# Moving GpSimd's join, VectorE's halving and the relu of c1 within the chunks of a two-layer cross network on eight cores

## The chip, the cores and the metric

The kernel runs on the 8 cores of one Trainium2 chip. Each core takes 128 of the 1024 rows of the batch, and no core waits for another. A time is the device time of the slowest core in microseconds (us). The comparison with the kernel before gives a ratio with a 95% interval.

## The reference, cut to what matters

Every row has 32 categorical fields. Each field's id picks a vector of 32 numbers from its table. Two layers of a cross network follow, then sums over the embedding axis and a small tower of three matrix products.

```python
e = jnp.stack([tbl_0[ids[:, 0]], ..., tbl_31[ids[:, 31]]], axis=1)   # (1024, 32, 32)
x0 = prev = e
for W in (filter_0, filter_1):
    z = jnp.einsum('bhd,bmd->bhmd', x0, prev).reshape(b, h * m, d)
    cur = jax.nn.relu(jnp.einsum('bpd,pn->bnd', z, W[0]))            # n = 128
    prev = cur
    outs.append(cur)
z = jnp.sum(jnp.concatenate(outs, axis=1), axis=-1)
h = relu(concat([z, dense_ctx]) @ W_top1 + b_top1); h = relu(h @ W_top2 + b_top2); y = h @ W_top3
```

The first layer's result is called c0 in the kernel, the second's c1. The change is about the last steps of c1 and of its sum over the embedding axis.

## The kernel before

A core cuts its 128 rows into 8 chunks of 16 rows. A chunk has 4 blocks of 128 lines, a line being one row of the batch at one place of the embedding axis. For the second layer, TensorE multiplies c0 of a block with a group of four fields' filters and writes the 128x512 result to one bank of a ring of 6 PSUM banks (`fill`, three matmuls L857 to L859, since each factor is split into a high and a low fp32r part). A chunk has 32 such banks, numbered 0 to 31. Each bank has to be scaled by the lines' own embedding values and summed over the fields. The string OWNER says who takes a bank from the ring:

- VectorE ("D") multiplies and adds four slices into `acc_dve` (`mac`, L655).
- ScalarE ("A") scales four slices (`scale`, L493). The first bank of a block starts the accumulators; the later ones go to `acc_pool` or to one of six buffers (`scaled_t`, and `w_raw` for the sixth), and GpSimd adds the buffers into `acc_pool` (`add`).

A whole chunk (0 to 6) has seven additions, 0 to 6, of two banks each: the banks 7 and 9, 10 and 12, 14 and 15, 17 and 19, 21 and 23, 25 and 27, 29 and 30. Additions 0 to 3 and 6 are DMAs that accumulate (L368), 4 and 5 are GpSimd's own (L370). Even additions go to blocks 0 and 1, odd ones to blocks 2 and 3, so each waits until the one two before it has landed (`wait_added(at - 2)`, in `add`).

The end of a chunk's c1 is done inside the next chunk, in these steps:

1. VectorE adds the two halves of `acc_pool` (`halve`, L668), after a given bank of the next chunk.
2. GpSimd adds `acc_dve` (part 0 of `finish`, L377, which waits for the halving) and then the two remaining parts into `c1` (part 1, L383). The two together are called the join. They stand in GpSimd's queue behind a given addition of the next chunk.
3. ScalarE makes the high part of relu(c1) (`relu_c1`, L427), VectorE the low part (`low_z1`, L661), each after a given bank.
4. TensorE sums both over the embedding axis with two matmuls (`add_z1`, L804 and L806), after a given bank.

Every engine works its own queue in order. The numbers at the top of the file fix where a step stands: POOL_FINISH for the join in chunks 1 to 6, DVE_HALVE, ACT_Z1, DVE_Z1 and PE_Z1 for the others. The last chunk, 7, has its own numbers (LAST_...).

Meanwhile the first layer of a later chunk is prepared. GpSimd gathers embedding rows (L338), one gather behind each of the additions 0 to 3 in chunks 0 to 4. When the fourth gather of a chunk has landed, SyncE writes them to scratch (L297) and loads them back in the shapes that the products need: seven loads of 256 KB, L310, L312 and L317, called the loads here. They run during the next chunk. VectorE multiplies (L599, L618), and the low parts are taken (L605, `lo_16` L624).

Of the kernel before, what the change touches and what calls it, by code (L numbers as in the profile page):

```python
# [71 lines left out]
OWNER_LAST = "AAADADAD" "ADADADAD" "AAADDAAD" "ADAADADD"  # L72


PE_TILE, PE_16, PE_Z1, PE_ECOL = (14, 16, 18, 20), 22, 28, 30
ACT_HI, ACT_16, ACT_ECOL, ACT_C0, ACT_KEEP, ACT_Z1 = (5, 7, 8, 11), 12, 31, 23, 27, 21
DVE_PROD, DVE_P16, DVE_LO, DVE_LO16 = (3, 5, 6, 8), 9, (10, 12, 13, 15), 16
DVE_HALVE, DVE_C0, DVE_Z0, DVE_Z1 = 15, 24, 29, 22
FIRST_LATE = 4
DMA_ADDS = (0, 1, 2, 3, 6)  # L80
POOL_GATHER = (0, 1, 2, 3)
POOL_FINISH, LAST_POOL_FINISH = (1, 1), (2, 3)

POOL_LO = [(0, 2), (0, 2)] + [()] * LAST

# [950 lines left out]
```

## Time and profile before

| | |
|---|---|
| median of 3 runs | 253.56 us (253.22 to 253.7) |
| the profiled execution | 254.89 us |
| its span on the slowest core, core 7 | 252.8 us |
| spans of the eight cores | 247.6 to 252.8 us |
| busy on core 7 | TensorE 93%, VectorE 89%, ScalarE 80%, GpSimd 62% |

The profiled execution took 2.1 us more than its slowest core's span. Busy time is a mean over stages: the start (to some 25 us), the whole chunks (to some 212 us, about 26.5 us each) and the last chunk with the tower. A matmul's record is longer than the distance to the next one, since matmuls overlap; the distance of starts, 0.23 us for one of 512 columns, is what counts.

### The profile page before, as it was taken

Reading aid. Unit: us, or ns where it says so; the run is one execution under the profiler, and the core shown is the slowest. Engines: PE = TensorE matmul, PEld = TensorE weight load, DVE = VectorE, ACT = ScalarE, POOL = GpSimd, SP = SyncE. Lnnn points to the kernel's source line nnn. Section 1 sums busy time; section 2 is a strip of 40 time slices with the busy share of each in tenths; the row PEclk is TensorE's granted clock in tenths of the full one; section 3 lists DMA queues with packets and bytes.
Section 4 is the critical chain, followed back from the end, with each engine's and each line's share of the span. In section 5 each row is a group of like instructions: output and inputs, shape, how many; then the busy total and the mean of one; then the engine's idle time right before and its main releaser. Section 6 shows DMA issues by size and latency. Waiting matters only on the chain. (4 is left out here: it accounts for less than half of the span.)

```text
span 252.8 us, 3849 instructions; the slowest of 8 cores (247.6 to 252.8 us)
## 1 busy us (share of the span) xinstructions
PE 235.9 (93%) x1021; PEld 185.2 (73%) x1021; DVE 223.8 (89%) x602; ACT 201.8 (80%) x679; POOL 155.6 (62%) x119
## 2 busy tenths in 40 slices
PE   7599979999999699999999999999999999986696
PEld 6377757888878588786878787877778887864485
DVE  1568999979998999989998999899989997599981
ACT  3357989899799597989799979999799989976601
POOL 4734765653783658684788378835663576788900
PEclk9979999999999979999999999999999999999999
DMA  5346957964975396829864985579554537800000
GB/s 121 71 86 179 263 126 146 233 186 90 191 213 124 76 236 133 193 50 222 187 137 104 212 191 128 110 178 234 128 104 83 83 71 162 239 0 0 0 3 0
DMA packets 19417, 33.45 MB, mean 132 GB/s; under 512 B 2242, under 2 KB 8900, under 8 KB 19396
## 3 DMA queue, kind: packets, MB, share of 16 engines
q0 software_dynamic: 7856, 15.21, 34.4%
q1 hardware_dynamic: 11396, 17.41, 23.0%
q10 hardware_dynamic: 144, 0.59, 0.9%
q8 instruction: 8, 0.13, 0.2%
q14 instruction: 13, 0.11, 0.1%
HBM read 17.61 MB, written 0.92 MB: 73 GB/s over the span
## 5 line engine op out<-in xcount | busy, mean ns | idle before, releaser
L655 DVE SCALAR_TENSOR_TENSOR acc_dve<-ring,ecol,acc_dve 128x128 f32<-128x128 f32 x448 | 122.7, 342 | 7.8 <-ACT acc_pool L493 4.3
L857 PE MATMUL ring<-f1l,c0h 128*128 128x512 f32 x256 | 103.2, 403 | 6.7 <-DVE acc_dve L655 4.4
L859 PE MATMUL ring<-f1h,c0l 128*128 128x512 f32 x256 | 101.5, 397 | 0.0
L858 PE MATMUL ring<-f1h,c0h 128*128 128x512 f32 x256 | 101.4, 396 | 0.0
L493 ACT ACTIVATE scaled_t<-ring,ecol 128x128 f32<-128x128 f32 x322 | 92.7, 418 | 8.5 <-PE ring L859 8.1
L857 PEld LDWEIGHTS ring<-f1l,c0h 128*128 128x128 f32 x256 | 48.4, 189 | 22.9 <-DVE acc_dve L655 7.5
L859 PEld LDWEIGHTS ring<-f1h,c0l 128*128 128x128 f32 x256 | 48.4, 189 | 11.2
L858 PEld LDWEIGHTS ring<-f1h,c0h 128*128 128x128 f32 x256 | 48.5, 189 | 10.3
L368 POOL DMA_DIRECT2D acc_pool<-scaled_t x30 | 31.1, 1045 | 32.0 <-ACT scaled_t L493 29.7
L370 POOL TENSOR_TENSOR acc_pool<-acc_pool,scaled_t 128x1024 f32<-128x1024 f32 (+2 forms) x23 | 41.7, 1814 | 11.8 <-DMA acc_pool<-scaled_t 9.0
L493 ACT ACTIVATE acc_pool<-ring,ecol 128x128 f32<-128x128 f32 x128 | 41.4, 398 | 3.1 <-PE ring L859 3.1
L338 POOL DMA_INDIRECT emb<-in_table,table_row x32 | 34.8, 1088 | 8.1 <-issue 7.5
L377 POOL TENSOR_TENSOR acc_pool<-acc_pool,acc_dve 128x1024 f32<-128x1024 f32 x7 | 18.6, 2663 | 11.6 <-DVE acc_pool L668 11.6
L449 ACT ACTIVATE hi<-prod 128x512 fp32r<-128x512 f32 (+1 forms) x36 | 21.4, 614 | 5.0 <-DVE prod L599 4.8
L599 DVE TENSOR_TENSOR prod<-eshift,e 128x512 f32<-128x512 f32 x28 | 25.3, 923 | 0.0
L493 ACT ACTIVATE acc_dve<-ring,ecol 128x128 f32<-128x128 f32 x64 | 20.6, 385 | 4.3 <-PE ring L859 3.7
L605 DVE TENSOR_TENSOR lo<-prod,hi 128x512 fp32r<-128x512 f32 (+1 forms) x32 | 20.9, 659 | 0.1
L493 ACT ACTIVATE w_raw<-ring,ecol 128x128 f32<-128x128 f32 x62 | 18.0, 393 | 3.3 <-PE ring L859 3.1
L370 POOL TENSOR_TENSOR acc_pool<-acc_pool,w_raw 128x1024 f32<-128x1024 f32 (+2 forms) x5 | 9.4, 1885 | 6.7 <-DMA acc_pool<-scaled_t 6.5
L832 PE MATMUL acc<-hi,f0l 128*128 128x512 f32 (+1 forms) x32 | 12.5, 394 | 0.4 <-ACT hi L449 0.4
L838 PE MATMUL acc<-lo,f0h 128*128 128x512 f32 (+1 forms) x32 | 12.2, 395 | 0.6 <-DVE lo L605 0.6
L624 DVE TENSOR_TENSOR x<-p,x 32x512 fp32r<-32x512 f32 (+1 forms) x9 | 12.0, 1329 | 0.3
(118 smaller groups left out, 210.7 us busy)
## 6 DMA issues: line engine op xcount, KB each, us to landing
acc_pool<-scaled_t POOLq DMA_DIRECT2D x18, 512.0 KB, 5.6
eshift<-scratch SPq DMA_DIRECT2D x28, 256.0 KB, 5.4
e<-scratch SPq DMA_DIRECT2D x21, 256.0 KB, 4.6
acc_pool<-scaled_t POOLq DMA_DIRECT2D x12, 256.0 KB, 8.3
w_raw<-in_w SPq DMA_DIRECT2D x8, 256.0 KB, 5.4
acc_pool<-w_raw POOLq DMA_DIRECT2D x3, 512.0 KB, 5.4
scratch<-emb SPq DMA_DIRECT2D x14, 64.0 KB
w_raw<-in_wt SPq DMA_DIRECT2D x1, 768.0 KB
```

The lines of the kernel that those rows point to most:

```text
L338: nc.gpsimd.indirect_dma_start(emb[:, c, j * D:(j + 1) * D], None, table, bass.IndirectOffsetOnAxis(ap=table_row[:, c, j:j + 1], axis=0)). ...
L368: nc.gpsimd.dma_start(s, more, accum_op=ALU.add).then_inc(dma_added[at % SUMS], 16)
L370: nc.gpsimd.tensor_tensor(s, s, more, ALU.add).then_inc(pool_added, 1)
L377: nc.gpsimd.tensor_tensor(s[:, :, 0:2], s[:, :, 0:2], acc_dve[:, c % 2], ALU.add).then_inc(joined, 1)
L449: nc.scalar.activation(hi[:, item, cols], prod[:, item, cols], ACT.Copy).then_inc(hi_ready, 1)
L493: one = nc.scalar.activation(into, ring[:, bank, x * N:(x + 1) * N], ACT.Copy, scale=ecol[:, c, k * F + h + x:k * F + h + x + 1])
L599: nc.vector.tensor_tensor(prod[:, item, cols], spread, e4[:, c % 2, cols], ALU.mult).then_inc(prod_ready, 1)
L605: nc.vector.tensor_tensor(lo[:, item, cols], prod[:, item, cols], hi[:, item, cols].bitcast(F32), ALU.subtract).then_inc(lo_ready, 1)
L655: nc.vector.scalar_tensor_tensor(out=acc, in0=t, scalar=e, in1=acc, op0=ALU.mult, op1=ALU.add).then_inc(mac_done, 1)
L857: pe.matmul(o, ch, f1l[:, h:h + HPB], start=True, stop=False)
L858: pe.matmul(o, ch, f1h[:, h:h + HPB], start=False, stop=False)
L859: pe.matmul(o, cl, f1h[:, h:h + HPB], start=False, stop=True).then_inc(filled, 1)
```

## The change

Five numbers of the tables change, and no instruction is added or removed. In chunks 1 to 6 the join moves from behind addition 1 to behind addition 3, the halving from bank 15 to 17, the high part of relu(c1) from bank 21 to 25, the low part from 22 to 26, and the sum's matmuls from bank 28 to 29.

```diff
-PE_TILE, PE_16, PE_Z1, PE_ECOL = (14, 16, 18, 20), 22, 28, 30
-ACT_HI, ACT_16, ACT_ECOL, ACT_C0, ACT_KEEP, ACT_Z1 = (5, 7, 8, 11), 12, 31, 23, 27, 21
+PE_TILE, PE_16, PE_Z1, PE_ECOL = (14, 16, 18, 20), 22, 29, 30
+ACT_HI, ACT_16, ACT_ECOL, ACT_C0, ACT_KEEP, ACT_Z1 = (5, 7, 8, 11), 12, 31, 23, 27, 25
-DVE_HALVE, DVE_C0, DVE_Z0, DVE_Z1 = 15, 24, 29, 22
+DVE_HALVE, DVE_C0, DVE_Z0, DVE_Z1 = 17, 24, 29, 26
-POOL_FINISH, LAST_POOL_FINISH = (1, 1), (2, 3)
+POOL_FINISH, LAST_POOL_FINISH = (3, 3), (2, 3)
```

GpSimd's queue in chunk 4, from addition 1 on, with what each instruction waits for; before:

```order
L368 DMA acc_pool<-w_raw 128x2x256 [waits scaled]
L377 TENSOR_TENSOR acc_pool<-acc_pool,acc_dve 128x4x256 [waits halved,mac_done]
L383 TENSOR_TENSOR c<-acc_pool 128x512 [waits z1_ready,joined]
L338 DMA emb<-in_table,table_row 128x32
L368 DMA acc_pool<-scaled_t 128x1024 [waits dma_added4,scaled]
L338 DMA emb<-in_table,table_row 128x32
L368 DMA acc_pool<-scaled_t 128x1024 [waits dma_added5,scaled]
L338 DMA emb<-in_table,table_row 128x32
L370 TENSOR_TENSOR acc_pool<-acc_pool,scaled_t 128x1024 [waits dma_added0,scaled]
```

and with the change:

```order
L368 DMA acc_pool<-w_raw 128x2x256 [waits scaled]
L338 DMA emb<-in_table,table_row 128x32
L368 DMA acc_pool<-scaled_t 128x1024 [waits dma_added4,scaled]
L338 DMA emb<-in_table,table_row 128x32
L368 DMA acc_pool<-scaled_t 128x1024 [waits dma_added5,scaled]
L377 TENSOR_TENSOR acc_pool<-acc_pool,acc_dve 128x4x256 [waits halved,mac_done]
L383 TENSOR_TENSOR c<-acc_pool 128x512 [waits z1_ready,joined]
L338 DMA emb<-in_table,table_row 128x32
L370 TENSOR_TENSOR acc_pool<-acc_pool,scaled_t 128x1024 [waits dma_added0,scaled]
```

The join (L377, L383) now stands behind additions 2 and 3. Those two wait for the landing of additions 0 and 1 (`dma_added4` and `dma_added5` here).

VectorE's queue in chunk 4, from the low part of bank 13 to bank 29 (L655 is the multiply-add, four to a bank; L630 makes c0's low part); before:

```order
L605 TENSOR_TENSOR lo<-prod,hi 128x512
L668 TENSOR_TENSOR acc_pool<-acc_pool 128x4x256
L605 TENSOR_TENSOR lo<-prod,hi 128x512
L655 SCALAR_TENSOR_TENSOR acc_dve<-ring,ecol,acc_dve 128x128 x4
L624 TENSOR_TENSOR x<-p,x 32x512
L655 SCALAR_TENSOR_TENSOR acc_dve<-ring,ecol,acc_dve 128x128 x12
L661 SCALAR_TENSOR_TENSOR z1l<-c,z1h 128x512
L655 SCALAR_TENSOR_TENSOR acc_dve<-ring,ecol,acc_dve 128x128 x4
L630 SCALAR_TENSOR_TENSOR c0l<-acc,c0h 128x512
L655 SCALAR_TENSOR_TENSOR acc_dve<-ring,ecol,acc_dve 128x128 x8
L636 TENSOR_REDUCE zsum<-c 128x16
```

and with the change:

```order
L605 TENSOR_TENSOR lo<-prod,hi 128x512 x2
L655 SCALAR_TENSOR_TENSOR acc_dve<-ring,ecol,acc_dve 128x128 x4
L624 TENSOR_TENSOR x<-p,x 32x512
L668 TENSOR_TENSOR acc_pool<-acc_pool 128x4x256
L655 SCALAR_TENSOR_TENSOR acc_dve<-ring,ecol,acc_dve 128x128 x16
L630 SCALAR_TENSOR_TENSOR c0l<-acc,c0h 128x512
L655 SCALAR_TENSOR_TENSOR acc_dve<-ring,ecol,acc_dve 128x128 x4
L661 SCALAR_TENSOR_TENSOR z1l<-c,z1h 128x512
L655 SCALAR_TENSOR_TENSOR acc_dve<-ring,ecol,acc_dve 128x128 x4
L636 TENSOR_REDUCE zsum<-c 128x16
```

The halving (L668) has moved behind the low part of the 16th shift (L624), and the low part of relu(c1) (L661) behind c0's low part and two more banks.

## Rows read from the trace of the kernel before

**Rows 1.** Windows view of chunk 4 (stretch: us, busy PE, PEld, DVE, ACT, POOL).
```profile
133.00:160.00 27.00, 27.00 (x117) 21.12 (x116) 26.23 (x73) 24.57 (x86) 18.62 (x13) 1.00 0.73 160
```
**Rows 2.** Timeline of GpSimd, chunk 4: start us, us, what, [idle before <-releaser].
```profile
145.93 1.23 POOL L368 DMA_DIRECT2D acc_pool<-w_raw  x1
148.76 2.71 POOL L377 TENSOR_TENSOR acc_pool<-acc_pool,acc_dve 128x1024 f32<-128x1024 f32 x1 [1.60 <-DVE acc_pool L668]
```
**Rows 3.** Line L368 in a window of chunk 4's addition 1 alone: issue to landing.
```profile
DMA to landing us min/median/max: 10.4/10.4/10.4
```
**Rows 4.** Timeline of TensorE, chunk 4: the sum's two matmuls.
```profile
156.83 0.40 PE L804 MATMUL misc<-z1h,rounded 128*28 128x512 f32 x1
157.06 0.39 PE L806 MATMUL misc<-z1l,rounded 128*28 128x512 f32 x1
```
**Rows 5.** Chunk 5: addition 1's landing (line L368, as above), GpSimd's additions 1 and 3.
```profile
DMA to landing us min/median/max: 9.7/9.7/9.7
...
172.47 1.17 POOL L368 DMA_DIRECT2D acc_pool<-scaled_t  x1 [1.39 <-ACT scaled_t L493]
...
182.75 0.84 POOL L368 DMA_DIRECT2D acc_pool<-scaled_t  x1 [2.12 <-DMA acc_pool<-scaled_t]
```
**Rows 6.** Last chunk: VectorE's halving, and the join's two parts on GpSimd (timelines).
```profile
220.83 1.23 DVE L668 TENSOR_TENSOR acc_pool<-acc_pool 128x1024 f32<-128x1024 f32 x1 [2.12 <-DMA acc_pool<-scaled_t]
...
222.20 2.38 POOL L377 TENSOR_TENSOR acc_pool<-acc_pool,acc_dve 128x1024 f32<-128x1024 f32 x1 [2.34 <-DVE acc_pool L668]
...
225.80 1.30 POOL L383 TENSOR_TENSOR c<-acc_pool 128x512 f32<-128x512 f32 x1
```
**Rows 7.** Timelines of ScalarE and VectorE: L427 and L661 of chunk 4, L624 of chunks 4 and 0.
```profile
153.22 0.63 ACT L427 ACTIVATE z1h<-c 128x512 fp32r<-128x512 f32 x1 [0.40 <-POOL c L383]
...
155.16 0.68 DVE L661 SCALAR_TENSOR_TENSOR z1l<-c,z1h 128x512 fp32r<-128x512 f32 x1
...
150.28 1.75 DVE L624 TENSOR_TENSOR x<-p,x 32x512 fp32r<-32x512 f32 x1
...
44.02 0.68 DVE L624 TENSOR_TENSOR x<-p,x 32x512 fp32r<-32x512 f32 x1
```
**Rows 8.** Chunk 1, core 7: addition 1 (line L368), its landing; TensorE's sum (timeline).
```profile
L368 POOL DMA_DIRECT2D acc_pool<-scaled_t x1: 1230/1230/1230, 63.2 to 63.2; - x1
...
DMA to landing us min/median/max: 8.2/8.2/8.2
...
74.11 0.39 PE L804 MATMUL misc<-z1h,rounded 128*28 128x512 f32 x1
```
**Rows 9.** The same of core 5, with that core's span.
```profile
core 5 of [0, 1, 2, 3, 4, 5, 6, 7], span 247.8 us
...
L368 POOL DMA_DIRECT2D acc_pool<-scaled_t x1: 1227/1227/1227, 62.1 to 62.1; - x1
...
DMA to landing us min/median/max: 10.3/10.3/10.3
...
72.96 0.39 PE L804 MATMUL misc<-z1h,rounded 128*28 128x512 f32 x1
```
**Rows 10.** Chunk 3's fourth gather (GpSimd), and the loads' first issue in chunk 4 (SyncE).
```profile
131.70 1.08 POOL L338 DMA_INDIRECT emb<-in_table,table_row  x1 [0.27 <-issue]
...
139.52 0.57 SPq L310 DMA_DIRECT2D e<-scratch  x1
```
**Rows 11.** Chunk 6's addition 1 (line L368): issue to landing; no loads run in that chunk.
```profile
DMA to landing us min/median/max: 3.6/3.6/3.6
```
**Rows 12.** Chunk 2: VectorE's products, TensorE's wait; the page's granted clocks (40 slices of 6.32 us).
```profile
81.23 4.95 DVE L599 TENSOR_TENSOR prod<-eshift,e 128x512 f32<-128x512 f32 x2
...
87.27 0.50 PE L857 MATMUL ring<-f1l,c0h 128*128 128x512 f32 x1 [1.98 <-DVE acc_dve L655]
...
PEclk9979999999999979999999999999999999999999
```
**Rows 13.** Last chunk: TensorE's sum (timeline).
```profile
232.62 0.42 PE L804 MATMUL misc<-z1h,rounded 128*28 128x512 f32 x1 [2.21 <-DVE z1l L661]
```

## The prediction
> **What bounds the kernel now.** I read the page first, then windows of one whole chunk, then the timeline of each engine in that chunk, and last the landings of the accumulating DMAs. In chunk 4 TensorE is busy for 27.00 us of 27.00 [rows 1]: in a whole chunk it sets the pace, and a step on another engine matters only once TensorE waits for it. GpSimd's timeline shows the part that moves: the DMA of addition 1 goes out at 145.93, and the join starts 1.60 us after GpSimd fell idle, as soon as VectorE has halved [rows 2]. The reader should see that the join does not wait for that DMA. It lands only 10.4 us after its issue [rows 3], at 156.3, long after the join. TensorE takes c1's sum at 156.83 [rows 4].
>
> **What the change puts ahead of the join.** Nothing is added; the order is. GpSimd's queue now has additions 2 and 3 ahead of the join. Addition 3 waits for addition 1's landing, so the join does too. Before, that wait stood behind the join and mostly ran out while the join worked; in chunk 5 it still shows as 2.12 us [rows 5].
>
> From that landing to TensorE's sum the chain is now serial:
> - Landing to the start of addition 3: chunk 5's addition 1 landed at 172.47 + 9.7 = 182.2, and addition 3 started at 182.75 [rows 5]: 0.55 us.
> - Issue of addition 3: 0.84 [rows 5], and up to 1.2 for others of its kind [rows 2]; I take 0.9.
> - The join: 2.38 + 1.30 [rows 6]. In chunk 4 L377 took 2.71 [rows 2]; the 0.3 more stay in the range.
> - High part 0.63, low part 0.68 [rows 7], and the hand-overs between engines: from the halving to the join, at 222.06 and 222.20, it took 0.14 [rows 6]. I allow 0.2 in all.
>
> Together 0.55 + 0.9 + 3.68 + 1.31 + 0.2 = 6.6 us.
>
> TensorE wants the sum one bank later than before: three matmuls 0.23 apart [rows 4], or 0.69 us. In chunk 4 that is 156.83 + 0.69 = 157.5, while the chain ends at 156.3 + 6.6 = 162.9. The stall would be 5.4 us. VectorE, whose low part stands ahead of the multiply-adds of banks 28 and 31, and ScalarE, whose high part stands ahead of banks 27, 29 and 30, stand still with it, so the ring is not emptied meanwhile either.
>
> **Chunk 1** has nothing of the change ahead of its addition 1, so its stall is read directly. Core 7: 63.2 + 8.2 + 6.6 = 78.0 against 74.11 + 0.69 = 74.8 [rows 8], 3.2 us. Core 5: 62.1 + 10.3 + 6.6 = 79.0 against 73.65 [rows 9], 5.3 us.
>
> **Chunks 2 to 5** shift against their own loads. With t for issue to landing of addition 1, the stall is t + 6.6 - (157.5 - 145.9) = t - 5.0. The loads follow the fourth gather by 139.52 - 131.70 = 7.8 us [rows 10]. That gather comes behind the join, 0.55 + 0.9 + 3.7 = 5.1 us after the landing, so the next loads begin t + 12.9 us after addition 1's issue. The next addition 1 is issued 172.47 - 145.93 = 26.5 us after this one [rows 2, 5], plus the stall, so t + 21.5. The loads thus begin 8.6 us ahead of it, where now it is 145.93 - 139.52 = 6.4. How much does that shorten t? From the loads' first issue to the landing it is 16.8 us in chunk 4 (156.3 - 139.5). If the landing keeps to the loads, t becomes 16.8 - 8.6 = 8.2 and the stall 3.2. If the gather also lands sooner, since no other DMA goes out just before it any more, a bit less. If the landing keeps to its own issue, t stays at 10.4 and the stall at 5.4. With no loads in the way t is 3.6 [rows 11] and there is no stall. I take 2.5 us, near the first of these, and keep 0 and 5.4 as ends. Chunk 6 has no loads: no stall.
>
> **What comes back.**
> - In chunk 2 VectorE's two products took 4.95 us, TensorE waited 1.98 us, and the slice from 88.5 to 94.8 shows a granted clock of 0.7 instead of 0.9 or more [rows 12]: part of it ran at the lower level, 1.2 GHz. That costs at most 0.3 x 6.32 = 1.9 and at least 0.2 x 6.32 = 1.3 us; I take 1.6. GpSimd's own additions lay over the products; after a stall they are done before the next products begin. I take all 3.6 us back on core 7. Cores without that wait get nothing here.
> - In the last chunk the halving waits 2.12 us for chunk 6's addition 6 [rows 6]. Additions 2 and 3 now go out before the join, so 4, 5 and 6 come some 2 us sooner. Between 0 and 2.1, I take 1.4, since TensorE also waits there for other things [rows 13].
> - VectorE's L624 took 1.75 us in chunk 4, where the join ran, and 0.68 in chunk 0, where GpSimd issued only DMAs [rows 7]. It now stands ahead of the halving and gets 1.07 us back in each of six chunks. TensorE sets the pace, so I count 0.
>
> On this the Trainium skill has a rule (SBUF — State Buffer, section Who interferes with whom): a VectorE instruction with two SBUF inputs and a GpSimd instruction that reads SBUF exclude each other for a whole instruction. The trace agrees (1.75 against 0.68 us). By the rule alone, with VectorE as the bound, the sum would be a gain of 6 x 1.07 = 6.4 us; by the row of TensorE it is 0.
>
> **The clock.** The stall of 1.98 us was followed by the lower level, at that price of 1.6 us. The wait of 2.21 us in the last chunk [rows 13] was not: the last slices all show 9 [rows 12]. Of five stalls I let two cost that: 3.2 us, with ends of 0 and 8.
>
> **Sum**, core 7: 3.2 + 4 x 2.5 + 3.2 - 3.6 - 1.4 = +11.4, on the profiled 254.89: 266.3. Core 5: 5.3 + 10 + 3.2 - 1.4 = +17.1 on its 247.8, with the 2.1 us that lie around a span 267.0. The profiled execution is 1.3 us above the median of 253.56; core 7 less that gives the forecast, **265.0 us**. With stalls of 1.5 to 3.2 us in chunks 2 to 5 and the clock's price between 0 and 5 it runs from 258 to 271.
>
> **The rivals.**
> - **The stalls stay long** (the landing keeps to its own issue, t at 10, the stall at 5). For it: from chunk to chunk the landing hardly moved, 8.2 to 10.4 us. Against it: 2 us more headroom. 265.0 + 4 x 2.5 = 275.
> - **Small stalls**, 1 us after chunk 1, and no loss of clock: 265.0 - 4 x 1.5 - 3.2 = 255.8, so 254 to 258.
> - **The join is in time, and the kernel gets faster.** The loads begin so much sooner that from chunk 2 on addition 1 lands within 5.0 us of its issue, as in chunk 6; from that point on there is no stall. Then only chunk 1 waits: core 7 254.9 + 3.2 - 3.6 - 1.4 = 253.1, core 5 249.9 + 5.3 - 1.4 = 253.8, and 1.3 less 252.5. Against it: the 8.6 us of headroom are half of the 16.8 that loads and additions take together.
> - **VectorE's freed time decides.** If GpSimd's additions are what holds VectorE, and VectorE what holds TensorE, the loss of chunk 2 and the last chunk's go, and chunk 1's wait is hidden by work that I do not see: 253.56 - 3.6 - 1.4 = 248.6. Against it: 27.00 of 27.00 [rows 1]. The rule of the Trainium skill named above is what speaks for it.
> - **The change does nothing that counts**: the later c1 fits into waits that two engines had to spare, 253.6. Against it: TensorE itself waits for the low part.
>
> **How the numbers follow.** Forecast 0.68, long stalls 0.14, small stalls 0.07, join in time 0.05, VectorE's time 0.03, no change 0.03. A measurement of this kernel can tell some 0.2% from no change. Faster: 0.05 + 0.03, and slower: 0.68 + 0.14 + 0.07 = 0.89; same 0.03. The range takes the forecast's own 258 to 271, goes up into the long stalls and down over part of the small ones: 256.5 to 274.
>
> **What would show it.** Right: GpSimd's addition 3 and the join in chunks 1 to 5 wait for a DMA on acc_pool; L427 on ScalarE waits for GpSimd's L383, L661 on VectorE for L427; and TensorE's L804 waits for L661 by 2 to 5 us in five chunks and not in chunk 6. L624 is down to 0.7 us, the last halving's wait is gone, and the granted clock shows one to three more dips. Wrong: L804 without a wait in chunks 2 to 5, or addition 1 landing within 5 us there; then the second or third rival holds. If L804 waits but the total hardly moves, chunk after chunk gives it back, and my pace-setter is wrong.

## The result, and the profile after

| | before | changed |
|---|---|---|
| median | 253.39 us (252.14 to 253.7, 4 runs) | 285.86 us (283.9 to 296.94, 4 runs) |
| ratio | | 1.1277, interval 1.1234 to 1.1321 |
| spans of the cores | 247.6 to 252.8 us | 276.6 to 283.7 us, core 0 the slowest |

Slower, as forecast, but 285.9 us where 265.0 was forecast and 274 was the end of the range. The loss is 32.5 us where 11.4 was forecast. Executions in which one die ran at a lower granted clock and took longer (the 296.94 here, some in most of the experiments, and all of the last one) are left out of the ratios.

TensorE's clock row on the page of the changed kernel (40 slices of 7.1 us, tenths of full speed):

```profile
PEclk9999999999957999689995999959999999999999
```

And one line of its waits (us in total, times, longest us):

```profile
PE misc L804 <- DVE z1l L661: 29.6, 7, 9.4
```

Before, TensorE waited for c1's low part only in the last chunk, 2.21 us [rows 13]. Now it waits for it seven times, 29.6 us in all, up to 9.4 us at once, and the clock row has dips to 5, 6, 5 and 5 near the longest of them. TensorE's timeline on core 0 shows the sum's first matmul in chunks 1, 2 and 5 (start us, us, what, [idle before <- releaser]):

```profile
84.80 0.63 PE L804 MATMUL misc<-z1h,rounded 128*28 128x512 f32 x1 [9.40 <-DVE z1l L661]
...
117.58 0.63 PE L804 MATMUL misc<-z1h,rounded 128*28 128x512 f32 x1 [5.18 <-DVE z1l L661]
...
214.67 0.41 PE L804 MATMUL misc<-z1h,rounded 128*28 128x512 f32 x1 [1.21 <-DVE z1l L661]
```

Chunks 3 and 4 repeat chunk 2 (5.20 and 5.23), chunk 6 repeats chunk 5 (1.21). So 27.4 us in chunks 1 to 6. What is late is the releaser, VectorE's L661, which took 0.68 us before [rows 7]. VectorE's timeline in chunks 2 and 5:

```profile
110.58 1.12 DVE L655 SCALAR_TENSOR_TENSOR acc_dve<-ring,ecol,acc_dve 128x128 f32<-128x128 f32 x4
111.78 5.74 DVE L661 SCALAR_TENSOR_TENSOR z1l<-c,z1h 128x512 fp32r<-128x512 f32 x1
117.45 1.11 DVE L655 SCALAR_TENSOR_TENSOR acc_dve<-ring,ecol,acc_dve 128x128 f32<-128x128 f32 x4
...
212.68 1.93 DVE L661 SCALAR_TENSOR_TENSOR z1l<-c,z1h 128x512 fp32r<-128x512 f32 x1
```

On core 0 it takes 5.74 us in each of the chunks 1 to 4 and 1.93 us in chunks 5 and 6, with no idle time ahead of it in chunk 2: its data were there. GpSimd's timeline over the same stretches says what ran beside it:

```profile
106.28 0.99 POOL L368 DMA_DIRECT2D acc_pool<-w_raw  x1
106.87 2.84 POOL L377 TENSOR_TENSOR acc_pool<-acc_pool,acc_dve 128x1024 f32<-128x1024 f32 x1
109.78 1.30 POOL L383 TENSOR_TENSOR c<-acc_pool 128x512 f32<-128x512 f32 x1
111.24 1.06 POOL L338 DMA_INDIRECT emb<-in_table,table_row  x1 [0.15 <-DMA acc_pool<-w_raw]
112.29 4.67 POOL L370 TENSOR_TENSOR acc_pool<-acc_pool,scaled_t 128x1024 f32<-128x1024 f32 x2
...
210.42 1.31 POOL L383 TENSOR_TENSOR c<-acc_pool 128x512 f32<-128x512 f32 x1
211.67 5.20 POOL L370 TENSOR_TENSOR acc_pool<-acc_pool,scaled_t 128x1024 f32<-128x1024 f32 x2
```

The join ends at 111.08, the last gather follows, and then additions 4 and 5, GpSimd's own, back to back until about 117.0. L661 stands at 111.78 to 117.52 and ends 0.56 us after them, about its own length. In chunk 5 there is no gather. There L661 comes at 212.68, 1.0 us after addition 4's start, and ends at 214.61, 0.55 us after addition 4; the pair takes 5.20 us instead of 4.67, so addition 5 had to wait in its turn.

Of the 27.4 us, L661's excess over 0.68 is 4 x 5.06 + 2 x 1.25 = 22.7 us. Of the other 4.7 us, 4.3 are the landing in chunk 1, just as the prediction described it: there L661 waited 4.30 us for ScalarE, and ScalarE for the join (GpSimd, then ScalarE):

```profile
73.68 0.90 POOL L368 DMA_DIRECT2D acc_pool<-scaled_t  x1 [2.17 <-DMA acc_pool<-scaled_t]
74.27 2.70 POOL L377 TENSOR_TENSOR acc_pool<-acc_pool,acc_dve 128x1024 f32<-128x1024 f32 x1
...
78.34 0.63 ACT L427 ACTIVATE z1h<-c 128x512 fp32r<-128x512 f32 x1 [4.42 <-POOL c L383]
```

In chunk 2 addition 1 landed within 3.7 us of its issue, where before it took 8.2 to 10.4 in chunks 1 to 5 [rows 3, 5, 8, 9]. Its loads had begun 16 us ahead of it (85.08 and 101.07), since the long stall of chunk 1 lay between. So in chunks 2 to 4 the landing holds nothing on this core. Core 2 fits this: its wait in chunk 1 was shorter, 5.86 us instead of 9.40, and in chunk 2 addition 1 took 5.7 us to land, and VectorE stood idle for 1.94 us ahead of L661.

The rest is the clock. The windows view of core 0, from the end of each of the first four waits to the end of the dip (us, busy PE with matmuls in brackets, then the same of PEld, DVE, ACT and POOL, granted clock, DMA share, GB/s):

```profile
84.80:88.31 3.51, 3.51 (x9) 2.56 (x10) 1.58 (x5) 1.14 (x5) 0.00 (x0) 0.50 0.39 113
117.58:122.44 4.86, 4.86 (x12) 3.57 (x13) 2.57 (x9) 1.31 (x5) 0.90 (x1) 0.50 0.75 207
150.96:156.58 5.62, 5.62 (x14) 4.18 (x15) 2.70 (x9) 1.78 (x7) 0.90 (x1) 0.50 0.83 221
184.71:190.71 6.00, 6.00 (x15) 4.47 (x16) 2.70 (x9) 2.17 (x9) 0.90 (x1) 0.50 0.84 203
sum 19.99, PE 19.98 PEld 14.78 DVE 9.55 ACT 6.40 POOL 2.69; mean PE 5.00 PEld 3.70 DVE 2.39 ACT 1.60 POOL 0.67
```

TensorE works throughout these 20.0 us at half speed, 1.2 GHz, after each wait of over 5 us. At the higher level, 2.4 GHz, the same work would take half of that, so the clock costs some 10.0 us, an estimate. Waits and clock make 27.4 + 10.0 = 37.4 us. Core 0 went from 247.6 to 283.7, 36.1 us; the 1.3 us between are about what the end gives back (the last halving waits 1.04 us, before 2.17 on this core). The sum does not close better than to a few us: in the executions of the kernel before that were taken beside the experiments, core 0's span went from 246.2 to 252.3 us.

### The profile page after: what moved, and what is told of

It is laid out like the page before. It is cut to its first block and busy times, and to the rows that moved or that the text cites. A ratio compares the mean times of both kernels' runs of the same rounds, so it can differ in the third digit from the quotient of the medians.

```text
span 283.7 us, 3849 instructions; the slowest of 8 cores (276.6 to 283.7 us)
## 1 busy us (share of the span) xinstructions
PE 241.7 (85%) x1021; PEld 189.7 (67%) x1021; DVE 234.6 (83%) x602; ACT 200.9 (71%) x679; POOL 153.9 (54%) x119
## 3 DMA queue, kind: packets, MB, share of 16 engines
q0 software_dynamic: 7856, 15.21, 29.6%
## 5 line engine op out<-in xcount | busy, mean ns | idle before, releaser
L655 DVE SCALAR_TENSOR_TENSOR acc_dve<-ring,ecol,acc_dve 128x128 f32<-128x128 f32 x448 | 123.3, 342 | 23.6 <-PE ring L859 23.1
L493 ACT ACTIVATE scaled_t<-ring,ecol 128x128 f32<-128x128 f32 x322 | 95.6, 438 | 33.9 <-PE ring L859 33.9
L857 PE MATMUL ring<-f1l,c0h 128*128 128x512 f32 x256 | 105.3, 411 | 5.2 <-DVE f1l L737 2.4
L858 PE MATMUL ring<-f1h,c0h 128*128 128x512 f32 x256 | 103.8, 405 | 0.0
L859 PE MATMUL ring<-f1h,c0l 128*128 128x512 f32 x256 | 103.4, 404 | 0.0
L368 POOL DMA_DIRECT2D acc_pool<-scaled_t x30 | 31.1, 1038 | 80.8 <-ACT scaled_t L493 78.6
L857 PEld LDWEIGHTS ring<-f1l,c0h 128*128 128x128 f32 x256 | 50.4, 197 | 20.8 <-DVE f1l L737 4.0
L859 PEld LDWEIGHTS ring<-f1h,c0l 128*128 128x128 f32 x256 | 50.0, 195 | 11.8
L338 POOL DMA_INDIRECT emb<-in_table,table_row x32 | 36.4, 1137 | 9.0 <-issue 7.0
L661 DVE SCALAR_TENSOR_TENSOR z1l<-c,z1h 128x512 fp32r<-128x512 f32 x7 | 27.5, 3928 | 4.6 <-ACT z1h L427 4.3
L804 PE MATMUL misc<-z1h,rounded 128*28 128x512 f32 x7 | 3.8, 536 | 29.6 <-DVE z1l L661 29.6
L804 PEld LDWEIGHTS misc<-z1h,rounded 128*28 128x28 f32 x7 | 0.8, 113 | 32.7 <-DVE z1l L661 32.7
L377 POOL TENSOR_TENSOR acc_pool<-acc_pool,acc_dve 128x1024 f32<-128x1024 f32 x7 | 19.0, 2718 | 2.4 <-DVE acc_pool L668 2.4
L599 DVE TENSOR_TENSOR prod<-eshift,e 128x512 f32<-128x512 f32 x28 | 18.6, 684 | 0.0
```

Of the source, the lines that this page charges most:

```text
L338: nc.gpsimd.indirect_dma_start(emb[:, c, j * D:(j + 1) * D], None, table, bass.IndirectOffsetOnAxis(ap=table_row[:, c, j:j + 1], axis=0)). ...
L368: nc.gpsimd.dma_start(s, more, accum_op=ALU.add).then_inc(dma_added[at % SUMS], 16)
L377: nc.gpsimd.tensor_tensor(s[:, :, 0:2], s[:, :, 0:2], acc_dve[:, c % 2], ALU.add).then_inc(joined, 1)
L493: one = nc.scalar.activation(into, ring[:, bank, x * N:(x + 1) * N], ACT.Copy, scale=ecol[:, c, k * F + h + x:k * F + h + x + 1])
L655: nc.vector.scalar_tensor_tensor(out=acc, in0=t, scalar=e, in1=acc, op0=ALU.mult, op1=ALU.add).then_inc(mac_done, 1)
L661: nc.vector.scalar_tensor_tensor(out=z1l[:], in0=c1[:, c % 2], scalar=0.0, in1=z1h[:].bitcast(F32), op0=ALU.max, op1=ALU.subtract).then_in ...
```

## The experiments

The first experiments ask which part of the change costs what, the later ones what holds the low part. Each is described against the kernel that it starts from, and each ratio is against the kernel before on the same chip.

**Join back.** The change, with the join where it was:

```diff
-POOL_FINISH, LAST_POOL_FINISH = (3, 3), (2, 3)
+POOL_FINISH, LAST_POOL_FINISH = (1, 1), (2, 3)
```

> The change with the join alone put back behind addition 1. Two theories of the loss. Lock: VectorE's low part L661 (5.74 us instead of 0.68) is held out by GpSimd's own additions 4 and 5, which now follow the join directly, so TensorE waits 5.2 us a chunk. Landing: the join waits for addition 1's landing. Both say that here no stall is left: L661 at 0.7 us, no wait of L804 in chunks 1 to 6. L624 should be at 0.7 us in place of 1.74. Time 250 to 253.5 us, against 253.4 before. If it stays above 260, the four bank numbers and not the join cost the time, and both theories fall.

Measured 258.0 us, ratio 1.0207 (1.0131 to 1.0283): 28 of the 32 us are the join's place, but the gain or tie that was expected did not come. No L804 waits in chunks 1 to 6, and L661 takes 0.68 us. What is left is lost late: on core 6 chunk 4's sum is taken at 156.13, before at 155.5, which is only its place one bank later, but chunk 6's at 210.60, before at 207.46, and the last chunk's halving waits for GpSimd (VectorE, then TensorE):

```profile
224.38 1.23 DVE L668 TENSOR_TENSOR acc_pool<-acc_pool 128x1024 f32<-128x1024 f32 x1 [4.89 <-POOL acc_pool L370]
...
226.70 0.49 PE L857 MATMUL ring<-f1l,c0h 128*128 128x512 f32 x1 [3.49 <-DVE acc_dve L655]
```

**Join halfway**, behind addition 2: `POOL_FINISH = (2, 2)` in the change.

> The change with the join behind addition 2. It then waits for addition 0's landing only, and addition 3 with its wait for addition 1 and two gathers stand between the join and additions 4 and 5. Lock: L661 stays at 0.7 us, so no stall in chunks 2 to 6, and the kernel is within 1% of before (252 to 256 us). Landing: addition 0 lands 2 to 3 us ahead of addition 1, so the stall in chunk 1 falls from 4.4 us to 1.5 or less, and some 1 us stays in chunks 2 to 5 where the loads run: 255 to 260 us.

Measured 260.6 us, ratio 1.027 (1.0198 to 1.0342), just above the second range. L661 takes 0.69 us in chunks 1 to 4, and L804 waits up to 2.6 us in these chunks: there the landings decide, of addition 0, for which addition 2 waits (4.67 us in chunk 4 on core 0). The longest wait, 4.06 us in chunk 5 on core 0, is another matter: there L661 took 3.03 us beside addition 4. So two separate mechanisms exist.

**Short additions.** The change, with GpSimd's additions 4 and 5 of chunks 0 to 6 reduced to 2 of 128 columns. The rest of these sums is left out. Lines from there on stand three further down (L661 is L664).

```diff
+                elif c < LAST:
+                    nc.gpsimd.tensor_tensor(s[:, :, :, 0:2], s[:, :, :, 0:2], more[:, :, :, 0:2],
+                                            ALU.add).then_inc(pool_added, 1)
```

> The change, with GpSimd's own additions 4 and 5 of chunks 0 to 6 cut to 2 of 128 columns: the rest of these two sums is left out. Semaphores and order stay. Lock: L661 back at 0.7 us, the 5.2 us of chunks 2 to 4 and the 1.2 us of chunks 5 and 6 go, and only chunk 1's wait of 4.4 us for the landing is left: 255 to 259 us. Landing: with shorter stalls the loads no longer run far ahead, addition 1 takes 7 to 9 us to land again in chunks 2 to 5 and the stalls come back at 2 to 3 us each: 262 to 268 us. If it stays at 286 us, neither is the cause.

Measured 270.3 us, ratio 1.0632 (1.0524 to 1.0739), over both ranges. The low part takes 0.69 us in chunks 1 to 5, so the additions are what held it. But only half of the loss goes: TensorE still waits 17.0 us in six waits, and ScalarE's relu 15.2 us in five for the join. Addition 1 lands in 5.6 to 9.6 us again in chunks 2 to 5. While the long waits of the low part stood there, the loads ran ahead and hid the landing; without them it comes back.

**Gather later.** The change, with the fourth gather behind addition 4 instead of 3:

```diff
-POOL_GATHER = (0, 1, 2, 3)
+POOL_GATHER = (0, 1, 2, 4)
```

> The change, with the fourth gather behind addition 4 in place of addition 3. Addition 4 then follows the join at once, the gather stands between additions 4 and 5. Lock: L661 asks during addition 4 and goes ahead when that is done, as in chunks 5 and 6, which have no gathers: 1.9 us instead of 5.7, a stall of 1.2 to 1.5 us in chunks 2 to 4. Since the gather is later and the stalls shorter, landing adds 1 to 3 us a chunk: 262 to 272 us. If L661 stays at 5 us or more, it is not the back-to-back pair of additions behind a gather that holds it out.

Measured 278.7 us, ratio 1.0982 (1.0915 to 1.1049), 7 us above the range. The low part falls to 2.15 us (it gets in behind addition 4 alone), and the landing again takes over a part: on core 7 L804 waits 26.1 us in all.

**Join only.** The kernel before with `POOL_FINISH = (3, 3)` and nothing else.

> The kernel before with the join alone moved behind addition 3; halving, relu, low part and sum stay at banks 15, 21, 22 and 28. Theory (the join's place brings both the wait for addition 1's landing and the meeting of the low part with GpSimd's additions 4 and 5): the low part L661 again takes 3 to 6 us in chunks 1 to 4, TensorE waits for it by 5 us or more in at least four chunks, total 278 to 295 us, no better than the whole change. Rival (the later places of the relu, the low part and the sum are what lets them meet the additions): the low part stays at 0.7 us, stalls are landing waits of 2 to 5 us, total 258 to 270 us.

Measured 275.1 us, ratio 1.0879 (1.0847 to 1.0911), below the first range and above the second. The low part is 0.69 us everywhere, as the rival said, so it is the later relu and low part that let it meet the additions. In its place ScalarE waits 28.2 us in six waits for the join, since the relu is still due at bank 21; additions 4 and 5 then get their buffers late, and addition 4 starts 1.08 us behind the low part instead of 0.51.

**Halving only.** The kernel before with `DVE_HALVE = 17`.

> The kernel before with the halving alone moved to bank 17. It is to place the 5 us that the change lost even without its join. Theory (the later halving makes the join end later, and with it additions 2, 3 and 5 of chunk 6, the products after chunk 5 and the last halving): 255 to 259 us, the last chunk's halving waits over 3 us. Rival (the later relu, low part and sum made that loss): 252 to 254 us, the last halving waits about 2 us as before.

Measured 260.2 us, ratio 1.0278 (1.0243 to 1.0314). That is 1.2 us above the theory's range, and for the larger part not by its reason: the last halving, which it named, waits 3.04 us, but that is only 0.9 more than before, and in each of six chunks the relu at bank 21 waits some 2.1 us for the join (12.8 in all) and TensorE then 1.3 for a c0 that ScalarE delivers late (L797, 7.2 in all). In the run with the join back the relu stood at bank 25 and had no such wait. What made that run 5 us slower is thus only partly placed: the last halving and its 3.49 us, some 2.4 us in chunks 5 and 6 with a cause that is not shown, and the rest open.

**Low part at bank 31.** The run with the join back, and:

```diff
-PE_TILE, PE_16, PE_Z1, PE_ECOL = (14, 16, 18, 20), 22, 29, 30
+PE_TILE, PE_16, PE_Z1, PE_ECOL = (14, 16, 18, 20), 22, 31, 30
-DVE_HALVE, DVE_C0, DVE_Z0, DVE_Z1 = 17, 24, 29, 26
+DVE_HALVE, DVE_C0, DVE_Z0, DVE_Z1 = 17, 24, 29, 31
```

> The change with its join moved back behind addition 1 (the run of 258.0 us), and with the low part at bank 31 and the sum behind bank 31, so that the low part is asked for at about the time at which GpSimd's additions 4 and 5 run although the join was done long before. Theory (GpSimd's additions hold the low part, whatever the join does): L661 takes 2 us or more in at least three of the chunks 1 to 6 and TensorE waits for it there, by 2 to 5 us each; total 266 to 285 us. Rival (the low part is only slow when the join has just ended or the relu was late): L661 0.7 us everywhere, waits under 1.5 us, total 256 to 265 us.

Measured 268.5 us, ratio 1.0628 (1.0601 to 1.0656), in the theory's range but against what it said of L661. Chunk 2, GpSimd and VectorE on core 5:

```profile
107.83 5.24 POOL L370 TENSOR_TENSOR acc_pool<-acc_pool,scaled_t 128x1024 f32<-128x1024 f32 x2 [0.24 <-DMA acc_pool<-scaled_t]
...
107.64 0.68 DVE L661 SCALAR_TENSOR_TENSOR z1l<-c,z1h 128x512 fp32r<-128x512 f32 x1
```

Here the low part's record starts 0.19 us ahead of addition 4's, takes its normal 0.68 us, and addition 4 is the one that is held (the pair takes 5.24 instead of 4.67). Only in chunks 5 and 6 does L661 take 1.65 and 1.67 us. The waits of 1.82 and 2.8 us are mostly the later place itself. Meeting the additions is not enough; who goes first decides.

**The 16th shift first.** The kernel before with `DVE_LO16 = 14` instead of 16: VectorE gets the 1.07 us of each chunk back that the prediction counted as 0.

> The kernel before with the low part of the 16th shift (L624) ahead of the halving, at bank 14 instead of 16, so that it no longer meets the join: VectorE is to get back the 1.07 us of L624 in each chunk, by the change's own means but with the join where it was. Theory (TensorE sets the pace of a chunk): L624 0.7 us, total 252 to 254 us, no difference. Rival (VectorE sets the pace): up to 6 us less, 247 to 251 us.

Measured 253.9 us, ratio 1.0051 (1.0027 to 1.0075): L624 is 0.68 us, and nothing is gained. VectorE does not set the pace.

**Relu back.** The change with `ACT_Z1 = 21`.

> The change with only the relu back at bank 21; join behind addition 3, halving at 17, low part at 26, sum at 29 stay. With the join alone moved (275.1 us) ScalarE stood still at the relu, so GpSimd's addition 4 got its buffer late and started 1.08 us after the low part instead of 0.51 us. Theory (those 0.5 us decide; the later relu is what lets addition 4 follow the low part so closely): the low part 0.7 us in chunks 1 to 4, TensorE waits 1 to 4 us there for the landing, 270 to 279 us. Rival (the join's place alone brings the meeting): the low part 5.7 us in chunks 2 to 4, 283 to 289 us.

Measured 284.4 us, ratio 1.1248 (1.1195 to 1.1302). The low part falls to 0.84 us, as expected, and the time does not fall: on core 6 ScalarE now stands still for 25.1 us in six waits at the relu, TensorE waits 7.1 us in chunk 1 for a bank that ScalarE has not emptied, up to 1.1 us more in the later chunks, and 12.5 us for the low part. A relu due at bank 21 cannot be had from a join behind addition 3; one loss replaces another of the same size.

**Two small memsets** on GpSimd ahead of addition 4 in chunks 1 to 4 of the change, one column each.

> The change with two more instructions on GpSimd in chunks 1 to 4: two memsets of one column each, ahead of addition 4, so that addition 4 starts a little later after the gather. Nothing else differs. Theory (the distance from the low part's start to addition 4's decides who goes first): once it is above the low part's 0.69 us, the low part takes 0.7 us instead of 5.7 in chunks 1 to 4, and TensorE's waits fall from 5 to 9 us to 1 to 5 us: 266 to 277 us, at least 9 us less than the change, by added work. If the two memsets together take less than 0.2 us, nothing changes: 284 to 287 us. Rival (the low part is held from the gather on, whatever follows): 5.7 us and more, 285 to 290 us.

Measured 284.3 us, ratio 1.1217 (1.1151 to 1.1283). They moved addition 4 by 0.06 us only, from 0.51 to 0.57 behind the low part. L661 took 5.80 us in chunks 2 to 4, and in chunk 1 between 0.69 and 5.79 us from core to core. This says little on the theory; a larger memset, further down, asks again.

**All additions as DMAs**, in the change:

```diff
-DMA_ADDS = (0, 1, 2, 3, 6)
+DMA_ADDS = (0, 1, 2, 3, 4, 5, 6)
```

> The change with additions 4 and 5 of the whole chunks as accumulating DMAs too, as 0 to 3 and 6 are; GpSimd then adds nothing itself beside the joins until the last chunk. Theory (lock): the low part 0.7 us everywhere; what is left is the landing, longer by the added traffic, 1 to 5 us in five chunks: 262 to 276 us. Rival (landing alone decides everything): two more DMAs of 512 KB a chunk make it no better, 283 to 300 us.

Measured 283.4 us, ratio 1.1215 (1.117 to 1.1261): the low part is 0.69 us in every chunk, and the time is the same. The rival named that time, but its ground, that the landing alone decides everything, is not what the waits show: in the change the additions held the low part, and here that hold is gone and other waits have its place. On core 7 ScalarE's relu waits 16.5 us in four waits for the join, L804 up to 4.9 us, and early on TensorE stands 6.28 us for VectorE's first low part:

```profile
PE misc L804 <- DVE z1l L661: 16.8, 5, 4.9
ACT z1h L427 <- POOL c L383: 16.5, 4, 4.9
...
PE acc L838 <- DVE lo L605: 6.3, 1, 6.3
```

**The same in the kernel before**, as a try for something faster than both.

> The kernel before with additions 4 and 5 as DMAs: a try for a version that beats both. If VectorE's products and low parts then meet no GpSimd addition, the wait of 2 us in chunk 2 and its loss of clock (1.6 us) go: 249 to 252 us. Against it: the added traffic slows the landings, the last halving and the loads: 254 to 262 us.

Slower: ratio 1.0594 (1.055 to 1.0638). The last halving waits 6.56 us for an addition's DMA on core 4, where it was 2.12 [rows 6].

**A gap ahead of addition 4**: the change with one memset of 512 columns on GpSimd in chunks 1 to 4.

```diff
+        table_row = sb("table_row", [P, CHUNKS, GATHERS], I32); nap = sb("nap", [P, 512])
...
-                    add(c, j)
+                    [nc.gpsimd.memset(nap[:], 0.0) for n in range(1) if j == 4 and 0 < c < 5]; add(c, j)
```

> The change with one memset of 512 columns on GpSimd ahead of addition 4 in chunks 1 to 4, so that addition 4 starts 0.3 us or more later than in the change, over 0.8 us after the low part's start. Theory A (the low part only needs to be through before addition 4 begins): 0.7 us, total 266 to 277 us. Theory B (the low part that is asked for during the gather is held until GpSimd's queue has a pause, whatever comes next): 5.7 us plus the memset, 285 to 291 us.

Measured 272.9 us, ratio 1.077 (1.0681 to 1.0859): four added instructions make the changed kernel 13 us faster. Chunk 2 on core 5, GpSimd and VectorE, and TensorE's waits for the low part in the whole run:

```profile
109.72 1.06 POOL L338 DMA_INDIRECT emb<-in_table,table_row  x1
110.75 0.57 POOL L407 MEMSET nap<- 128x512 f32 x1
111.24 4.75 POOL L370 TENSOR_TENSOR acc_pool<-acc_pool,scaled_t 128x1024 f32<-128x1024 f32 x2
...
110.27 0.69 DVE L661 SCALAR_TENSOR_TENSOR z1l<-c,z1h 128x512 fp32r<-128x512 f32 x1 [2.52 <-ACT z1h L427]
```

```profile
PE misc L804 <- DVE z1l L661: 19.5, 7, 5.7
```

L661 is asked for at the same distance from the gather as in the change, during it, and takes 0.69 us, since addition 4 starts 0.97 us behind it. L804 now waits 5.70, 2.57, 2.90, 1.98, 4.11 and 1.20 us in chunks 1 to 6: the landing, and in the last two, where no memset was put, 1.5 and 1.2 us of the additions.

**A gap ahead of addition 5** instead: the same memset with `j == 5`.

> The change with the same memset between additions 4 and 5. Theory C (the second addition follows the first without a pause, and that is why the low part gets in behind both): with something between that does not read SBUF the low part goes behind addition 4 alone, 3.2 to 3.8 us instead of 5.74, TensorE's waits in chunks 1 to 4 fall by about 2 us each, total 274 to 280 us. Rival (the order was settled before addition 4, for both): 6 us and more, 285 to 291 us.

Measured 288.7 us, ratio 1.1398 (1.1301 to 1.1494): the rival. L661 takes 6.20 us, from 113.67 in chunk 2, and ends behind addition 5 although GpSimd did a memset for 0.56 us between the two:

```profile
114.18 2.38 POOL L370 TENSOR_TENSOR acc_pool<-acc_pool,scaled_t 128x1024 f32<-128x1024 f32 x1
116.45 0.56 POOL L407 MEMSET nap<- 128x512 f32 x1
116.94 2.37 POOL L370 TENSOR_TENSOR acc_pool<-acc_pool,scaled_t 128x1024 f32<-128x1024 f32 x1
```

**Low part two banks later**: the change with `DVE_Z1 = 28`.

> The change with the low part behind VectorE's bank 28 instead of 26, so that it is asked for about 1 us later, during addition 4, as in chunks 5 and 6 of the change, where it took 1.93 us. Theory (asked for during an addition it gets in behind that one, asked for during the gather it gets in behind both): 1.5 to 2.5 us in chunks 1 to 4, so that a later low part ends sooner; TensorE's waits there 2 to 4 us instead of 5.2, total 272 to 280 us. Rival (additions 4 and 5 run as one whatever the low part does): it ends where it ended, total 284 to 288 us.

There is no ratio here; cores 4 to 7 of the profiled execution took 276.0 to 282.5 us, in the change 276.6 to 282.7. No difference: the rival. Asked for 0.50 us after addition 4's start, L661 took 4.74 us and ended where it had ended, behind both additions (chunk 2, core 5, GpSimd and VectorE):

```profile
113.01 4.68 POOL L370 TENSOR_TENSOR acc_pool<-acc_pool,scaled_t 128x1024 f32<-128x1024 f32 x2
...
113.51 4.74 DVE L661 SCALAR_TENSOR_TENSOR z1l<-c,z1h 128x512 fp32r<-128x512 f32 x1
```

## Why the prediction missed

The direction and the place were right, the size was not: the time lies 12 us above the range.

- **The join waits for addition 1's landing: right.** In chunk 1 addition 3 waits 2.17 us for the DMA and the join follows it. From addition 3's issue (73.68) to the low part's start (79.01) it took 5.33 us; the chain gave 0.9 + 3.68 + 0.63 and some 0.1 for the hand-overs, 5.3.
- **"Low part 0.68" in that chain: the step that failed.** It was read where L661 stood before, between join and additions [rows 7]. Put off to bank 26 it meets GpSimd's additions 4 and 5, which now follow the join and one gather directly. It took 5.74 us four times and 1.93 twice, 22.7 us more than counted. Short additions, additions as DMAs and a gap ahead of addition 4 each bring it back to 0.7 us. The row that warned was at hand: two products of VectorE took 4.95 us beside the same additions [rows 12]. It was used for what the change gives back and not asked of the instruction that the change moves there.
- **The stalls of chunks 2 to 5, 2.5 us each: hidden in the change, there without the low part's hold.** In the change addition 1 landed in 3.7 us in chunk 2, and on core 0 nothing waited for it. With the gap ahead of addition 4, TensorE waited 2.57, 2.90, 1.98 and 4.11 - 1.47 = 2.6 us on core 5. In chunk 1 3.2 us were forecast for core 7 and 5.3 for core 5; in the change, less the hold, it was 4.6 (9.69 - 5.06) and 2.0 (4.80 - 2.78), with the gap 5.7 on core 5. So the size was right, but not which core waits longer. That the landing follows the loads was right; that another stall would send the loads far ahead was not seen.
- **The clock, 3.2 us: too small.** Some 10.0 us on core 0. The four longest waits lie between 5.2 and 9.4 us, where 2 to 5 were forecast, and each was followed by the lower level.
- **What comes back: about right.** No product is held any more, and the last halving's wait is 1.04 us, 1.1 less, where 1.4 was taken. On core 0 there was no product wait to win, and core 0 is the slowest now.
- **L624's 1.07 us, counted as 0: right.** L624 is down to 0.68 us, and with that alone the kernel before gains nothing (1.0051).
- **The rivals.** The one for long stalls came nearest in time, 275 us, but by a landing that was late in every chunk; that did not happen. Its place was taken by a mechanism that had no line in the sum.

The Trainium skill (SBUF — State Buffer, section Who interferes with whom) says that a VectorE instruction with two SBUF inputs and a GpSimd instruction that reads SBUF shut each other out for the whole instruction. The prediction quoted it for L624, which gets away from the join; the same rule applied to L661 in its new place gives the hold. The trace agrees with it: 0.56 and 0.55 us from the end of the addition to the end of L661, in chunks 2 and 5.

Left open: why in chunks 1 to 4 the low part goes behind both additions. The same section says that the one that issues first goes first. The records don't bear that out by their starts: 0.51 us ahead of addition 4 L661 lost, 0.15 to 0.22 us ahead it won (low part at bank 31, core 5). In every chunk where it lost twice, addition 4 followed the gather without a pause (with two small memsets, 0.06 us later); a memset between the two additions changed nothing, and asking later changed nothing. In chunks 5 and 6, with no gather ahead, and with the gather between the additions it went behind the first alone.

The gather right ahead does not decide it by itself. In chunk 1 of the change, L661 went behind addition 4 alone on cores 2 and 5, though the gather stood there as on the other cores (core 5, VectorE, then GpSimd; with the gap ahead of addition 5, three cores did the same):

```profile
75.30 3.46 DVE L661 SCALAR_TENSOR_TENSOR z1l<-c,z1h 128x512 fp32r<-128x512 f32 x1 [1.99 <-ACT z1h L427]
...
75.81 2.38 POOL L370 TENSOR_TENSOR acc_pool<-acc_pool,w_raw 128x1024 f32<-128x1024 f32 x1
78.13 2.86 POOL L370 TENSOR_TENSOR acc_pool<-acc_pool,scaled_t 128x1024 f32<-128x1024 f32 x1
```

Addition 5 waits for the landing of addition 3. On these two cores that came 0.2 us before addition 4's recorded end, on the other six 0.4 to 1.0 us before it, and there L661 went behind both. At bank 31 addition 4, which L661 passed, had itself just waited 0.24 us for a DMA. So L661 lost to additions that had long been free to start, and won against additions that came free late; an addition may hold its turn before its recorded start. That is a reading and not shown, and chunks 5 and 6 are not explained by it: there ScalarE had freed addition 5 some 0.53 us before addition 4's end, and L661 still got in between. No run separated these readings, and the start that the profile records need not be the moment at which an engine gets its access.

No version tried beats the kernel before. Nearest are the 16th shift first (1.0051) and the join back (1.0207).

## What to carry to other kernels

When a step moves, read what every other engine does at its **new** time, in the new order of the queues: VectorE's step of 0.68 us cost 5.74 beside two GpSimd additions that it had not met before. A duration from the old place is only a lower bound for an instruction that another engine can shut out. And stalls stand in for one another: taking 20 us of the low part's hold away gave back 13, since the landing that had been hidden behind it came out; so undo causes one at a time, and expect less than their sum.

## What the hardware showed that was not expected

- A memset of 0.57 us on GpSimd, ahead of an addition that follows a gather, took L661 from 5.74 to 0.69 us; two memsets that moved the addition by 0.06 us did nothing, and the same 0.57 us between the two additions made it 6.20.
- The engine that is shut out can be either: GpSimd's pair took 5.20 and 5.24 us instead of 4.67 where L661 got in ahead of one of them.
- The granted clock was at half for 20.0 us of work on core 0, each time after TensorE had stood for 5 us or more. After the waits of 1.21 us in chunks 5 and 6 it stayed at full.
